# First 16 units of the kernel tensor in eight transfers of 2 units, with no hold for the gathers

### What does this kernel compute?

```python
e = jnp.stack([tbl_f[ids[:, f]] for f in range(40)], axis=1)      # 1024 x 40 x 128
p, q = e[:, row, :], e[:, col, :]                                  # the 780 pairs i < j
z = jnp.einsum('bnd,end,bne->bn', p, kernel, q)                    # kernel: 128 x 780 x 128
h = jnp.concatenate([z, dense_ctx], axis=1)                        # 1024 x 796
h = jnp.maximum(h @ W_top1 + b_top1, 0.0)                          # 512
h = jnp.maximum(h @ W_top2 + b_top2, 0.0)                          # 256
y = h @ W_top3
```

### What was edited?

The first 16 units come in eight loads of 2 units (rows of 4 KB) and not in 4, 4 and 8. The hold of load 1 is gone. As loads have other numbers now, the tables that name loads are renumbered: fields 12 to 14 are gathered after load 6 (units 12 and 13), fields 15 to 17 after load 7 (units 14 and 15), fields 18 to 20 after load 8 (units 16 to 23), and so on; before, these waited for units 8 to 15, 16 to 23 and 24 to 31. The small loads and the first part of W1 follow load 9 (units 24 to 31) where they followed units 16 to 23. Two loads in flight stay.

```diff
-LOAD_SIZES = [4, 4] + [8] * ((UNITS - sum([4, 4]) - 3) // 8) + [1] * 3
+LOAD_SIZES = [2] * 8 + [8] * ((UNITS - sum([2] * 8) - 3) // 8) + [1] * 3
 RAW = 56
 IN_FLIGHT = 2
-
-HELD, GATHERS_AHEAD = 1, 6
...
 GATHERS_FIRST = 12
-GATHERS_AFTER = (0, 0, 3, 3, 3, 3, 2)
+GATHERS_AFTER = (0, 0, 0, 0, 0, 0, 3, 3, 3, 3, 3, 2)
...
-SMALL_AT, W2_AT = 3, 20
+SMALL_AT, W2_AT = 9, 25
...
                 if l >= IN_FLIGHT:
                     sp.wait_ge(k_loaded[l - IN_FLIGHT], 16)
-                if l == HELD:
-
-                    sp.wait_ge(gathered[GATHERS_AHEAD - 1], 16)
                 sp.dma_start(raw_cols(u, 0, n * COLS),
                              kernels[:, u * COLS:(u + n) * COLS]).then_inc(k_loaded[l], 16)
```

### What did one profiled run look like?

The page is one execution under the profiler, slowest core; times in us unless marked ns, Lnnn a source line. Parts: engine busy times, 40 slices in busy tenths (PEclk is TensorE's granted clock), DMA queues, the critical chain, the costliest instruction groups (busy, mean ns, idle before and its releaser), DMA issues.

```text
span 213.1 us, 3085 instructions; the slowest of 8 cores (210.9 to 213.1 us)
## 1 busy us (share of the span) xinstructions
PE 189.7 (89%) x570; PEld 94.4 (44%) x570; DVE 162.4 (76%) x762; ACT 143.9 (68%) x953; POOL 38.7 (18%) x47
## 2 busy tenths in 40 slices
PE   0190785999989999999999999999999999999985
PEld 0050341545436544554445454454544544544463
DVE  0032294789865989878989979898799899899963
ACT  2020136497785698969887968859968979689740
POOL 5772053154313303321330000000000000000000
PEclk9997599999999999999999999999999999999999
DMA  5559999999999999999999999999999999410000
GB/s 72 191 138 259 311 342 316 328 340 322 315 328 342 314 323 321 331 311 295 339 311 332 334 319 328 294 348 298 313 339 299 327 338 325 148 41 0 2 0 3
DMA packets 7345, 56.13 MB, mean 263 GB/s; under 512 B 1792, under 2 KB 2305, under 8 KB 4126
## 3 DMA queue, kind: packets, MB, share of 16 engines
q1 hardware_dynamic: 6046, 53.31, 77.8%
q0 software_dynamic: 1280, 2.62, 4.3%
HBM read 55.93 MB, written 0.00 MB: 262 GB/s over the span
## 4 chain that ended last, share of the span: by engine, by line
PE 75%; DMA 14%; ACT 4%; POOL 2%; issue 2%; DVE 1%; SPq 0%; DVEq 0%
PE psum L422 69%; DMA k_raw<-kernels 8%; DMA x<-tbl,idx 5%; ACT psum L310 4%; PE psum L404 3%; POOL x L284 2%; PE psum L382 1%; DMA idx<-ids 1%; PE psum L449 1%; DVE psum L336 1%; PE psum L396 1%; PE psum L389 0%; PE psum L456 0%; DVE psum L329 0%; ACT hT L302 0%
## 5 line engine op out<-in xcount | busy, mean ns | idle before, releaser
L422 PE MATMUL psum<-k_raw,xT 128*128 128x512 f32 (+3 forms) x440 | 176.1, 553 | 0.0
L310 ACT ACTIVATE psum<-psum 128x128 f32<-128x128 f32 x460 | 120.3, 262 | 36.0 <-DVE psum L329 32.6
L422 PEld LDWEIGHTS psum<-k_raw,xT 128*128 128x128 f32 x440 | 79.5, 195 | 78.0 <-issue 70.5
L336 DVE SCALAR_TENSOR_TENSOR psum<-psum,x 128x128 f32<-128x128 f32 x320 | 83.0, 325 | 37.4 <-PE psum L422 22.1
L329 DVE TENSOR_TENSOR psum<-psum,x 128x512 f32<-128x512 f32 x115 | 81.8, 715 | 8.0 <-PE psum L422 5.4
L310 ACT ACTIVATION_READ_ACCUMULATOR psum<-psum 128x1 f32 x460 | 85.5, 186 | 0.0
L284 POOL DMA_INDIRECT x<-tbl,idx x40 | 37.9, 946 | 72.2 <-DMA k_raw<-kernels 62.7
L336 DVE DVE_READ_ACCUMULATOR psum<-psum,x 128x1 f32 x320 | 45.3, 142 | 0.0
L382 PE MATMUL psum<-ident,x 128*128 128x128 f32 x39 | 9.8, 311 | 19.6 <-DMA x<-tbl,idx 17.7
L296 ACT ACTIVATE xT<-psum 128x128 f32<-128x128 f32 (+2 forms) x25 | 8.1, 324 | 23.9 <-PE psum L382 22.2
L382 PEld LDWEIGHTS psum<-ident,x 128*128 128x128 f32 x39 | 5.6, 151 | 30.7 <-issue 26.0
(11 more groups left out here) (11 smaller groups left out, 3.4 us busy)
## 6 DMA issues: line engine op xcount, KB each, us to landing
k_raw<-kernels SPq DMA_DIRECT2D x23, 2048.0 KB, 14.0
k_raw<-kernels SPq DMA_DIRECT2D x2, 1024.0 KB
w<-W SPq DMA_DIRECT2D x6, 256.0 KB, 14.6
k_raw<-kernels SPq DMA_DIRECT2D x3, 256.0 KB, 3.0
x<-tbl,idx POOLq DMA_INDIRECT x40, 8.4
w<-W SPq DMA_DIRECT2D x1, 512.0 KB, 13.2
w<-W SPq DMA_DIRECT2D x1, 56.0 KB
idx<-ids SPq DMA_DIRECT2D x1, 20.0 KB, 1.8
```

The lines of the kernel that those rows point to most:

```text
L310: last = nc.scalar.activation(products, products, ACT.Copy, accum_out=h[:, DENSE + p:DENSE + p + 1])
L336: last = nc.vector.scalar_tensor_tensor(dots, dots, 1.0, x[:, i, :], ALU.mult, ALU.mult, accum_out=h[:, DENSE + p:DENSE + p + 1])
L422: last = nc.tensor.matmul(bank_cols(bank(u), start, stop), xT[:, field_slot(j), :], raw_cols(u, start, stop), start=True, stop=True)
```

### How long did it take before?

| | |
|---|---|
| time, median of 3 runs | 217.0 us (215.62 to 217.16) |
| profiled execution, its own time | 215.22 us |
| its span | 213.1 us |
| PE busy | 189.7 us (89%) |
| DVE busy | 162.4 us (76%) |
| ACT busy | 143.9 us (68%) |
| L382 transposes, idle before them | 19.6 us, 17.7 of it for gathers |
| L284 gathers, idle before them | 72.2 us, 62.7 of it for kernel loads |
| kernel load of 8 units, issue to landing | 14.0 us (median) |
| gather, issue to landing | 8.4 us (median) |

### Did it help?

New time over old: 0.9915, so faster.

The changed kernel takes 214.62 us (median of 13 runs, 213.71 to 215.56) against 217.0 us; the ratio is 0.9915, 95% interval 0.9888 to 0.9943. (The ratio sets fast runs against fast runs, and those of the kernel before took 215.37 to 217.64 us, so it is not 214.62 / 217.0.) It is faster, by 0.85% and not by the 3.7% that was forecast, and 214.62 lies above the forecast range. The profiled execution of the changed kernel (215.49 us) is one of its longer ones, and that of the kernel before (215.22 us) a short one, so their spans are as good as equal, 213.4 and 213.1 us. The gain is seen when all eight cores are looked at: the median core went from 212.6 to 210.4 us, the slowest from 213.1 to 213.4.

What follows compares the result with a forecast made beforehand. The prediction took TensorE's shortage of fields in the early stretch as what could be won: unit 13 near 28 instead of 37.2 us, 9 us, taken as 8: 217.0 - 8.0 = 209.0 us, range 205.5 to 213.5.

Steps and rivals of the forecast that it cites:

- TensorE is short of fields ahead of 40 us and runs without a gap from 60 us on, so the gain must come from the start.: Start of the kernel: TensorE busy 39.63 of 40 us from 60 us on, but only 0.66 us in the first ten.
- First gathers about 1 us later, 4 us for a gather among the small loads, field 7 near 16, and so unit 3 near 16.: First gathers: 1 MB in flight gives 4 us a gather; field 7 lands near 16 us, not 22.13, starting unit 3.
- the sum: TensorE from unit 3 near 16 us, 1.1 to 1.2 us per unit and transpose, reaches unit 13 near 28: 9 us gained.
- Units and gathers at 250 GB/s, so that load 6 (units 12 and 13) lands near 16 us and field 12's gather goes out at 18.: Early loads: 4 MB of units and the gathers at 250 GB/s; field 12's gather issued about 18 us, not 28.63.
- 8.5 to 10 us for field 12's gather.: Gather of field 12, with 8-unit loads in flight, takes 8.5 to 10 us and lands near 27 us.
- The 37.2 us: Time at which TensorE reached unit 13 before the change, against which the forecast set its arrival near 28 us.
- The loads move forward as far as the units, so no new wait for kernels.: Later kernel loads: they come earlier by as much as the units, so no new TensorE wait for kernels should follow.

### Why was the prediction right in direction and wrong in size?

The main cause: the two halves of the change work against each other. One half drops the hold (the second load no longer waits for the sixth gather), the other cuts the first 16 units into eight loads. Without the hold, and with the load sizes as they were, the kernel took 212.56 us (0.9786 of the kernel before); with the small loads and the hold it took 220.19 us (1.0108); with both edits 214.62 us (0.9915). Removing the hold gains about 2%, and cutting 16 units into eight loads gives back 1.3% of it. The forecast, 209.0 us with a range of 205.5 to 213.5, put a gain on the whole and no cost on the small loads.

- *TensorE is short of fields ahead of 40 us and runs without a gap from 60 us on, so the gain must come from the start.* Right. On core 2 the way from the transpose of field 19 to the end took 152.7 us in the kernel before, 152.6 in the changed one and 152.7 with the hold removed alone.
- *First gathers about 1 us later, 4 us for a gather among the small loads, field 7 near 16, and so unit 3 near 16.* The gathers are right: the first transposes came at 9.96 us against 9.18, and on the four cores where landings are recorded field 7 landed 4.1 to 5.0 us after its issue, at 15.9 to 16.7 us. What follows for TensorE is wrong. On the slowest core field 4 came only at 14.73, so that the first unit started at 14.97 and not at 11.43, and the next three units started 1.9, 1.9 and 1.5 us apart, not the 1.1 to 1.2 us that the sum takes for a unit: their 128x512 matmuls took 1.06 us each, as they do later at half the clock, against 0.59 at the full one. So unit 3 started at 20.3 us. From there on ten units took 10.1 us, a little less than the sum had.
- *Units and gathers at 250 GB/s, so that load 6 (units 12 and 13) lands near 16 us and field 12's gather goes out at 18.* This is the step that failed. At that rate the 14 units alone, 3.67 MB, end at 15.9 us, so the sum had left nothing for the gathers' 0.79 MB nor for the load that is in flight behind; on the slowest core 4.70 MB moved before load 6 landed at 24.3 us. The rate was missed as well: 58 GB/s in the first 5 us and 229 from there to 24.3, with two 512 KB loads in flight of which each took 6.5 us to land (median). I estimate from these numbers that bytes left out and the lower rate cost about 4 us each. The gather went out at 24.51, not 18. With four 2-unit loads in flight the traffic ran at 260 to 311 GB/s between 5 and 20 us, and with 4 and 8 units a load and no hold at 280 to 323, so bytes in flight are a main part of the rate. The Trainium skill, "DMA: Bandwidth & Descriptors", section "Measured", advises batching DMAs to 1 MiB or more for at least 75% of peak; the trace agrees in direction, 231 GB/s for 512 KB loads against 303 for 1 and 2 MB ones from 10 to 15 us, two loads in flight in both. Four 512 KB loads in flight gave 272 there, so the size of one load is not the whole of it.
- *8.5 to 10 us for field 12's gather.* Right: from 24.51 to 33.33, 8.8 us. TensorE reached unit 13 at 33.5 us and not near 28. The 37.2 us that this is set against belong to one core, the last of the eight; on the other seven the kernel before transposed field 12 at 34.7 to 36.0 us, so there was less to gain on them.
- *The loads move forward as far as the units, so no new wait for kernels.* Wrong. Units 8 to 15 landed 0.8 us earlier than before on core 2, but units 16 to 23 1.3 us later and units 32 to 39 1.8 us later (53.52 against 51.76 us). With two loads in flight, the load of units 16 to 23 now waits for units 12 and 13 (24.3 us) and not for units 4 to 7 (20.0 us). Five of the eight cores waited for kernels, for 0.7 to 2.9 us; with the hold removed alone units 32 to 39 landed at 44.8 us and no core waited.
- *Nothing was said of the clock.* On six of eight cores the idle stretch before field 12 (2.87 us on core 2) was followed by three units in 4.2 to 5.4 us and not 2.8; in the kernel before it was so on two. That took back 1.7 of the 1.9 us that core 2 had gained. The Trainium skill, "TensorE: Matmul & The Clock Gate", section "Part 1: The HAM clock gate", says that idling sets TensorE back to 1.2 GHz; the granted clock of 0.80 to 0.85 behind the gap agrees. Not every gap did this: in the kernel before, 2.59 and 3.15 us of idle time ahead of the same field on two cores were followed by three units in 2.8 us.

The gap itself was not the whole loss that could be dropped: with fields 12 to 17 gathered without any wait for loads, the kernel took 218.23 us. There VectorE and ScalarE stood still for 4 to 8 us around 20 to 27 us on four cores, from a cause that stays open, and two others waited about 5 us for the kernels of unit 16.

Nor is the whole of the 1.3% explained by the late loads. Deeper small loads (214.98 us), four loads of 4 units (215.66) and four small loads followed by an eight (214.91) all repaired the loads, and none reached the 212.56 us of the hold removed alone. In each, two or three cores ran at half the clock for a time between 20 and 45 us, next to an idle stretch of TensorE, and the slowest core is the metric. The idle stretches had several ends: with deeper small loads ScalarE's copy of a field, which stood behind sums that waited for VectorE; with four small loads the gathers of fields 7 and 8. With the hold removed alone no core had such a stretch. Which core this strikes was not settled; nor were these three, with intervals of about 1% to either side, told apart from one another.

### What carries over to other kernels?

When a change has two parts that act on the same queue, sum each part by itself: here one was worth 2% and the other cost over 1%. Loads cut smaller with the same number in flight put fewer bytes in flight, and the loads behind them pay for it (units 32 to 39 at 53.5 us and not 44.8), so list the landing times of the following loads and not only of the first. An earlier start of the compute engine is worth nothing until the next thing that it needs comes earlier too: the work ahead of it only ends sooner, and the gap can cost the clock as well (2.87 us idle here, then 1.7 us lost at half the clock). When a rate is turned into a landing time, add up all bytes that share the engines: here gathers and the next load were left out. And where a wait is put down to an engine, ask what that engine had waited for before blaming a transfer.

### What did the runs show of the hardware that was not expected?

- A longer burst of gathers did not slow the ones already under way, where this can be read: with 12 in a row the ninth landed 4.4 to 4.9 us after its issue, with 18 in a row 4.1 to 4.7 us, on the four cores with recorded landings. On the other four VectorE and ScalarE stood still with 18 in a row, and the kernel was slower.
- Bytes in flight trade one for the other: 1, 2 and 3 to 4 MB of kernel loads gave 231, 272 and 303 GB/s from 10 to 15 us on core 2, and first transposes at 9.96, 12.85 and 12.57 us. By the Trainium skill, "DMA: Bandwidth & Descriptors", section "Queues, rings and completion order", each DMA engine takes its queues in turn, a packet at a time; that fits gathers and loads slowing each other, but no run here separates it from other causes.
- The clock column reads 1.00 ahead of about 20 us in the changed kernel, yet the first 128x512 matmuls of core 2 took 1.06 us each, as behind field 12, where the column falls to 0.80; at 1.00 behind 21 us they took 0.59. Ahead of the first recorded change of the clock the durations are the better guide.
- Among cores that run the same program, the spread in one execution grew from 2.2 us (210.9 to 213.1) in the kernel before to 4.3 us (209.1 to 213.4) in the changed one, and was 2.8 us with the hold removed alone.
